# The pooled row's loop in four strips of 128 columns, with mean and variance by one-column products

### What does this kernel compute?

```
x_norm = layer_norm(x, in_gamma, in_beta)
thought = x_norm[:, -1, :] @ agg_w + agg_b            # 16 x 512
for _ in range(4):
    t = layer_norm(thought, pn_gamma, pn_beta)
    t = gelu(t @ d1_w + d1_b)                         # 16 x 2048
    thought = thought + (t @ d2_w + d2_b)
broadcast = (thought @ bc_w + bc_b)[:, None, :]
gate = sigmoid(x @ gate_w + gate_b)                   # 1600 x 512
out = layer_norm(x + gate * broadcast, out_gamma, out_beta)
```

### What does the change do?

The groups of 32 output partitions no longer hold partial sums of all 512 columns. Group j now holds strip j, the output columns 128 j to 128 j + 127, summed over all inputs, so each product has four times as many matmuls of 128 columns. The sum over groups (`add_parts`) goes, and so do its copies. The thought, its carry and the bias stay in strips, 128 partitions x 128 columns, and one transpose turns them. The mean comes from each strip's own mean by a one-column product with a matrix `spread` of quarters; the variance from the strips' variances and squared deviations by a second such product. The broadcast product is turned by one transpose and finished by one DVE operation. The two bias rows are loaded by eight transfers instead of two. The evictions and normalisations of the gate's input, and the gate products, are dealt out in another order.

```diff
-            def add_parts(i):
-                pe.wait_ge(down_kept, i + 1)
-                pe.matmul(ps_pv[0:B, :], pick[:, :], parts, start=True, stop=True).then_inc(th_ready, 1)
+            def spread_mean(i):
+                pe.wait_ge(th_mv_made, i + 1)
+                pe.matmul(mean_all, spread, th_mv[:, 0:1], start=True, stop=True).then_inc(th_mean_done, 1)
+
+            def spread_var(i):
+                pe.wait_ge(th_spread_made, i)
+                pe.matmul(var_all, spread, th_spread[:, :], start=True, stop=True).then_inc(th_var_done, 1)
+
+            def in_strips(bank, parts):
+                for n, (t, w) in enumerate(parts):
+                    for j in range(KD):
+                        mm = pe.matmul(bank[32 * j:32 * j + 32, 0:P], t, w[:, j * P:(j + 1) * P], start=(n == 0),
+                                       stop=(n == len(parts) - 1))
+                return mm
...
             def think(s):
...
-                for i in range(KD):
-                    pe.wait_ge(hid_ready, 2 * s + i // 2 + 1)
-                    for j in range(FJ):
-                        mm = pe.matmul(ps_s[32 * j:32 * j + 32, 1, :], hid_t[:, KD * i + j, :], d2[:, KD * j + i, :],
-                                       start=(i == 0), stop=(i == KD - 1))
-                mm.then_inc(down_done, 1)
...
+                down = [(hid_t[:, KD * i + j, :], d2[:, KD * j + i, :]) for i in range(KD) for j in range(FJ)]
+                for h in range(2):
+                    pe.wait_ge(hid_ready, 2 * s + h + 1)
+                    for n8, (t, w) in list(enumerate(down))[8 * h:8 * h + 8]:
+                        for j in range(KD):
+                            mm = pe.matmul(ps_s[32 * j:32 * j + 32, 1, 0:P], t, w[:, j * P:(j + 1) * P],
+                                           start=(n8 == 0), stop=(n8 == 15))
+                mm.then_inc(down_done, 1)
+                if s == STEPS - 1:
+                    gate_products(3, 28, 4)
+                    return
                 if half == 0:
-                    turn_x2(n, 3)
-                else:
-                    gate_products(n, 26, 4)
-                add_parts(s + 1)
-                if half == 0:
-                    gate_products(n, 0, 17)
+                    gate_products(n, 0, 4)
+                    spread_mean(s + 2)
+                    gate_products(n, 4, 3)
+                    spread_var(s + 2)
+                    gate_products(n, 7, 12)
                 else:
-                    gate_products(n, 30, 18 if n == 2 else 6)
+                    gate_products(n, 28, 4)
+                    spread_mean(s + 2)
+                    gate_products(n, 32, 3)
+                    spread_var(s + 2)
+                    gate_products(n, 35, 13)
...
-            for k in range(KD):
-                mm = pe.matmul(ps_s[32 * k:32 * k + 32, 0, :], th_t[:, k, :], bc[:, k, :], start=True, stop=True)
-            mm.then_inc(up_done, 1)
-
-            gate_products(3, 39, 4)
+            in_strips(ps_s[:, 0, :], [(th_t[:, k, :], bc[:, k, :]) for k in range(KD)]).then_inc(up_done, 1)
+
+            gate_products(3, 36, 3)
             pe.wait_ge(up_kept, 2 * STEPS + 1)
-            for m in range(KD):
-                mm = pe.matmul(ps_pv[:, m * B:(m + 1) * B], hid[:, m * P:(m + 1) * P], pick[:, :], start=True,
-                               stop=True)
-            mm.then_inc(bc_done, 1)
-            gate_products(3, 43, 5)
+            pe.transpose(ps_pv[:, 0:P], hid[:, 0:P], ident[:, :]).then_inc(bc_done, 1)
+            gate_products(3, 39, 9)
...
+            def measure(i):
+                wait_apart("dve", dve, th_ready, i)
+                dve.bn_stats(th_st[:, :], thought).then_inc(th_st_made, 1)
                 wait_apart("dve", dve, th_st_made, i + 1)
                 dve.bn_aggr(th_mv[:, :], th_st[:, :]).then_inc(th_mv_made, 1)
-                dve.wait_ge(th_mv_made, i + 1)
-                dve.tensor_scalar(th_var[:, :], th_mv[:, 1:2], scale, eps, ALU.mult, ALU.add).then_inc(th_var_ready, 1)
+                dve.wait_ge(th_mean_done, i)
+                dve.tensor_tensor(th_dev[:, :], th_mv[:, 0:1], mean_all, ALU.subtract).then_inc(th_dev_made, 1)
+                dve.wait_ge(th_dev_made, i)
+                dve.scalar_tensor_tensor(out=th_spread[:, :], in0=th_dev[:, :], scalar=th_dev[:, 0:1],
+                                         in1=th_mv[:, 1:2], op0=ALU.mult, op1=ALU.add).then_inc(th_spread_made, 1)
+                dve.tensor_copy(th_mean[:, :], mean_all).then_inc(th_mean_kept, 1)
+                dve.wait_ge(th_var_done, i)
+                dve.tensor_scalar(th_var[:, :], var_all, 1.0, EPS_IN, ALU.mult, ALU.add).then_inc(th_var_ready, 1)
...
-                dve.tensor_tensor(parts, ps_s[:, 1, :], carry, ALU.add).then_inc(down_kept, 1)
+                dve.tensor_tensor(thought, ps_s[:, 1, 0:P], carry, ALU.add).then_inc(th_ready, 1)
```

More of the change, by code:

```diff
@@ L127, in xattn_ffn @@
         warm = sb("warm", [1, 2])
-        minus_half = sb("minus_half", [L, B])
+        minus_half = sb("minus_half", [P, B])
         vecs = sb("vecs", [P, 5, KD])
@@ L144, in xattn_ffn @@
         row_inv = sb("row_inv", [L, 2, 8])
[L145 to L148, removed]
+        th_st = sb("th_st", [P, 6])
+        th_mv = sb("th_mv", [P, 2])
+        th_dev, th_spread, th_mean, th_var, th_rstd = (
+            sb(n, [P, 1]) for n in ("th_dev", "th_spread", "th_mean", "th_var", "th_rstd"))
+        half_bc_b = sb("half_bc_b", [P, KD])
         o_sum, o_minus, o_squares, o_var, o_rstd = (
@@ L194, in xattn_ffn @@
         probs = [c_arena[0:L, KD * M + i * UNIT:KD * M + (i + 1) * UNIT] for i in range(2)]
-        hid = parts = c_arena[:, 0:D]
+        hid = c_arena[:, 0:D]
         z_t = c_arena[:, D:D + FS * B]
-        carry = c_arena[:, 800:800 + D]
-        thought = carry[0:B, :]
+        carry, thought, normed_strips, d2_strips = (c_arena[:, 800 + i * P:800 + (i + 1) * P] for i in range(4))
         hid_t = c_arena[:, 800 + D:800 + D + FS * 32].rearrange("p (f n) -> p f n", f=FS)
@@ L204, in xattn_ffn @@
         last_row, th_norm = stage[0:B, 0, :], stage[0:B, 1, :]
-        d2_rows = stage[0:B, 3, :]
+        spread = stage[:, 2, 0:P]
         gamma_row, beta_row = (w_arena[0:L, i * D:(i + 1) * D] for i in range(2))
@@ L221, in xattn_ffn @@
         hid_bank = [ps_pt[:, 0, :], ps_pv]
+        turned_strips = ps_pt[:, 1, 0:P].rearrange("p (k n) -> p k n", k=KD)
+        mean_all, var_all = ps_pv[:, 0:1], ps_pt[:, 0, 0:1]
         open_bank = [ps_tr, ps_pv, ps_pt[:, 0, :], ps_pt[:, 1, :]]
@@ L266, in xattn_ffn @@
             sem(n) for n in ("th_ready", "th_st_made", "th_mv_made", "th_var_ready", "th_rstd_ready", "th_normed"))
+        th_dev_made, th_spread_made, th_mean_kept, th_mean_done, th_var_done, spread_made = (
+            sem(n) for n in ("th_dev_made", "th_spread_made", "th_mean_kept", "th_mean_done", "th_var_done",
+                             "spread_made"))
         th_kept = sem("th_kept")
-        (tht_done, tht_scaled, tht_ready, up_done, up_kept, upt_done, z_ready, hid_ready, down_done,
-         down_kept) = (sem(n) for n in (
+        (tht_done, tht_scaled, tht_ready, up_done, up_kept, upt_done, z_ready, hid_ready, down_done) = (sem(n) for n in (
              "tht_done", "tht_scaled", "tht_ready", "up_done", "up_kept", "upt_done", "z_ready",
-             "hid_ready", "down_done", "down_kept"))
+             "hid_ready", "down_done"))
         bc_done, bc_ready = sem("bc_done"), sem("bc_ready")
@@ L436, in _ @@
             sp.wait_ge(low_made["fg"], KD)
-            sp.wait_ge(hid_zeroed, 3)
-            for dst, name in ((thought, "agg_b"), (d2_rows, "d2_b")):
-                sp.dma_start(dst, a[name].to_broadcast([B, D])).then_inc(bias_row_loaded, 16)
+            sp.wait_ge(hid_zeroed, 2)
+            for dst, name in ((carry, "agg_b"), (d2_strips, "d2_b")):
+                for j in range(KD):
+                    sp.dma_start(dst[32 * j:32 * j + 32, :], a[name][:, j * P:(j + 1) * P].to_broadcast([32, P])
+                                 ).then_inc(bias_row_loaded, 16)
             sp.wait_ge(done["o"], KD * NG)
@@ L864, in turn_thought @@
                 wait_apart("pe", pe, th_normed, i + 1)
-                for k in range(KD):
-                    t = pe.transpose(ps_pt[:, 1, k * B:(k + 1) * B], th_norm[:, k * P:(k + 1) * P], ident[0:B, 0:B])
-                t.then_inc(tht_done, 1)
-            def add_parts(i):
-                pe.wait_ge(down_kept, i + 1)
-                pe.matmul(ps_pv[0:B, :], pick[:, :], parts, start=True, stop=True).then_inc(th_ready, 1)
+                if i:
+                    t = pe.transpose(ps_pt[:, 1, 0:P], normed_strips, ident[:, :])
+                else:
+                    for k in range(KD):
+                        t = pe.transpose(ps_pt[:, 1, k * 32:k * 32 + B], th_norm[:, k * P:(k + 1) * P],
+                                         ident[0:B, 0:B])
+                t.then_inc(tht_done, 1)
```

(175 more changed lines are left out.)

3 lines of the change are left out of this document (1 added, 2 removed).

### What does the profiler show before the change?

The page is one execution under the profiler, slowest core; times in us unless marked ns, Lnnn a source line. Parts: engine busy times, 40 slices in busy tenths (PEclk is TensorE's granted clock), DMA queues, the critical chain, the costliest instruction groups (busy, mean ns, idle before and its releaser), DMA issues.

```text
span 400.1 us, 7907 instructions
## 1 busy us (share of the span) xinstructions
PE 354.2 (89%) x2975; PEld 276.3 (69%) x2976; DVE 265.3 (66%) x522; ACT 179.2 (45%) x384; POOL 116.2 (29%) x123
## 2 busy tenths in 40 slices
PE   1999989999999999999999999799999999984541
PEld 0687877789788799789689888699755365342320
DVE  1767888308898346899453988865367456138996
ACT  1375555631654432564441456721141122139892
POOL 1220623162424030434130243802000100008784
PEclk9999999999999999999999999999999999996555
DMA  6965040000020000020000011193750000101333
GB/s 220 336 160 123 4 180 2 1 2 2 2 75 0 2 1 0 0 74 0 0 0 2 2 56 52 28 393 116 309 219 2 2 0 2 41 2 42 87 98 103
DMA packets 6850, 27.36 MB, mean 68 GB/s; under 512 B 1190, under 2 KB 1318, under 8 KB 5278
## 3 DMA queue, kind: packets, MB, share of 16 engines
q1 hardware_dynamic: 6814, 26.90, 19.9%
HBM read 23.58 MB, written 3.28 MB: 67 GB/s over the span
## 4 chain that ended last, share of the span: by engine, by line
PE 59%; DVE 16%; ACT 13%; issue 8%; POOL 3%; DVEq 0%; DMA 0%; ACTq 0%; POOLq 0%
PE ps_mm L487 34%; PE ps_mm L858 5%; PE ps_heads L910 4%; PE ps_heads L886 3%; PE ps_heads L621 3%; DVE kv_arena L1487 3%; DVE probs_t L1485 2%; ACT c_arena L1320 2%; DVE probs_t L1495 2%; ACT kv_arena L1088 2%; ACT kv_arena L1045 2%; PE ps_pv L635 2%; ACT kv_arena L1079 2%; DVE kv_arena L1841 2%; PE ps_heads L607 1%
## 5 line engine op out<-in xcount | busy, mean ns | idle before, releaser
L1902 POOL TENSOR_TENSOR kv_arena<-kv_arena,probs_t 100x720 f32<-100x720 f32 x32 | 45.6, 1427 | 76.8 <-DVE probs_t L1500 75.6
L1079 ACT ACTIVATE kv_arena<-kv_arena 100x720 f32<-100x720 f32 x32 | 25.6, 801 | 62.1 <-DVE kv_arena L1487 62.1
L487 PE MATMUL ps_mm<-c_arena,wkv_arena 128*128 128x360 f32 x128 | 43.1, 475 | 0.0
L1870 POOL TENSOR_TENSOR ctx_l<-c_arena,ctx_h 128x384 fp32r<-128x384 f32 (+5 forms) x24 | 16.0, 696 | 56.4 <-ACT ctx_h L1056 56.4
L1495 DVE TENSOR_REDUCE probs_t<-kv_arena 100x8 f32<-100x720 f32 x32 | 28.7, 896 | 4.0 <-ACT kv_arena L1079 4.0
L1485 DVE TENSOR_REDUCE probs_t<-ps_heads 100x8 f32<-100x720 f32 x32 | 28.9, 902 | 3.7 <-PE ps_heads L607 3.6
L487 PEld LDWEIGHTS ps_mm<-c_arena,wkv_arena 128*128 128x128 f32 x128 | 23.1, 192 | 11.1 <-issue 1.3
L1487 DVE TENSOR_TENSOR kv_arena<-ps_heads,probs_t 100x720 f32<-100x720 f32 x32 | 29.0, 908 | 1.1
L1508 DVE SCALAR_TENSOR_TENSOR t_arena<-t_arena,ps_mm 128x400 f32<-128x400 f32 x16 | 9.1, 570 | 30.2 <-PE ps_mm L487 30.2
L621 PE MATMUL ps_heads<-ident,kv_arena 100*90 100x100 f32 x256 | 27.4, 249 | 0.8 <-DVE kv_arena L1487 0.4
L1088 ACT ACTIVATE kv_arena<-ps_heads 90x800 f32<-90x800 f32 x32 | 26.6, 830 | 3.0 <-PE ps_heads L621 2.9
(11 more groups left out here) (197 smaller groups left out, 865.4 us busy)
## 6 DMA issues: line engine op xcount, KB each, us to landing
w_arena<-in_d SPq DMA_DIRECT2D x2, 2048.0 KB, 8.0
kv_arena<-in_d SPq DMA_DIRECT2D x2, 2048.0 KB, 11.2
out<-kv_arena SPq DMA_DIRECT2D x16, 200.0 KB
c_arena<-in_ctx_tail SPq DMA_DIRECT2D x4, 720.0 KB, 5.0
x<-in_x SPq DMA_DIRECT2D x1, 2400.0 KB
wkv_arena<-in_wk SPq DMA_DIRECT2D x1, 1024.0 KB, 5.2
a_arena<-in_wq SPq DMA_DIRECT2D x1, 1024.0 KB, 9.9
stage<-in_wv SPq DMA_DIRECT2D x1, 1024.0 KB, 9.9
```

The source lines that it names most:

```text
L487: mm = pe.matmul(ps_mm[bank][0:rows, 0:cols], lhs, rhs, start=(n == 0), stop=(n == len(mats) - 1))
L1079: act.activation(w, w, ACT.Exp, scale=SCALE).then_inc(raised, 1)
L1870: s = pool.tensor_tensor(low, raw, high.bitcast(F32), ALU.subtract)
L1902: pool.tensor_tensor(w, w, inv, ALU.mult).then_inc(divided, 1)
```

### How long did it take before?

| what | value |
|---|---|
| median of three runs | 402.28 us (401.84 to 402.5) |
| profiled execution: its time / its span | 401.86 us / 400.1 us |
| PE busy | 354.2 us, 89% |
| PE weight loads busy | 276.3 us, 69% |
| DVE busy | 265.3 us, 66% |
| ACT busy | 179.2 us, 45% |
| POOL busy | 116.2 us, 29% |
| TensorE busy from 287 to 359 us | 69.39 us of 72.00 |
| share of PE in the chain that ended last | 59% |

### What happened to the run time?

Run time went down by 0.83%.

| what | before | after |
|---|---|---|
| median | 402.28 us (401.84 to 402.66, 5 runs) | 399.13 us (398.43 to 400.19, 5 runs) |
| ratio to before | 1 | 0.9917, 95% interval 0.9901 to 0.9933 |
| profiled execution: its time / its span | 401.86 / 400.1 us | 398.43 / 396.6 us |

What follows compares the result with a forecast made beforehand. TensorE was taken to bound the kernel where the change acts. The terms -5.8 - 0.7 - 0.7 - 0.9 - 0.9 + 0.8 + 3.6 + 1.4 = -3.2 us gave 399.1 us, range 396.5 to 401.8 us.

Steps and rivals of the forecast that it cites:

- The main mechanism: From 285 to 357 us TensorE is nearly always busy, so its own time, new queue waits and the end's order count.
- The main cause: Loop: five pick products (sums over groups) of 1.03 us removed with their own idle time, -5.8 us.
- One for one: Loop: the five removed pick products of 1.03 us come off TensorE's time in full, within the -5.8 us.
- Short matmuls side by side: Down product: 64 matmuls of 128 columns instead of 16 of 512 cost +0.2 us a step, +0.8 in all.
- The strongest way to slower: Down products: weight loads not hidden behind 128 columns, four products cost 6 us more, time 405 us; slower 0.09.
- One-column products: Eight added, each with two loads of 0.12 us and about 0.2 us for the stream's break: +3.6 us.
- The waits for the mean: Each mean product waits for three DVE operations, about 0.35 us beyond what four gate products cover: +1.4 us.
- The step that failed: Steps with few gate products: the vector engine's 512-column operations shrink, taking about 0.9 us off waits.
- The turns: Wide transposes replace sets of four small ones: -0.7 us.
- The broadcast's turn: Seven of eight records of this transpose go, whose loads alone take 0.97 us: -0.7 us.
- The end: Nine gate products instead of five follow the broadcast's turn; ScalarE's 1.18 us raise stops delaying the last eviction: -0.9 us.

### Why was the prediction right, and where its terms missed?

The forecast was 399.1 us (396.5 to 401.8) for a kernel of 402.28, with faster at 0.80; 399.13 was measured. The main mechanism, that TensorE's own time counts where gate products fill its waits, was right. That the total came within 0.03 us is luck: one term had the wrong sign and two waits were left out, about 3 us too little in all, and removed work that was under-priced and added work that was over-priced made up for it.

**The main cause.** TensorE is the bound, and the sum over the four groups, a product of 16 rows by 512 columns at five places, stood on its path. Five such products put back into the changed kernel as idle work raised its ratio to before from 0.9917 to 1.0044, 5.1 us, 1.0 us each. The prediction took 5.8 us for them with their idle time. Held against the stream of gate products, which start 0.182 us apart, the five cost 6.7 us in the trace before: each pushed the next gate product back by 1.06 to 1.42 us, waits of 0.45 us at two places included, and the one behind that by 0.1 us more. What replaced them, four pairs of one-column products with their waits, cost 4.6 us by the same measure.

**One for one, with an exception.** The prediction took the product's time off the path everywhere. With the sum taken over a quarter of the columns in the kernel before, 2.3 us were saved of the 3.2 us that the products lost. In two of the five places the next gate product then waited 0.45 us for an eviction by the vector engine. The change also moves that eviction forward, so that it runs beside the down product (it starts at 301.79 us, the product at 301.31), and after the change no gate product waits for it. So the removal and the new dealing of the transposes belong together.

**Short matmuls side by side.** The prediction allowed 0.2 us a step for four times as many matmuls; it was 0.07 (3.70 us for 128 records, 3.63 for 32). The strongest way to slower, loads that are not hidden, did not happen. The recorded weight loads of the four down products rose from 4.5 to 13.8 us, beside 14.8 us of matmuls, and added 0.07 us a step at most. The Trainium skill's page "TensorEngine Tiling (Array Packing)", section "Key Properties", says that different tiles can load weights and multiply in parallel; this trace agrees, with 0.029 us per record in four column groups, loads included.

**One-column products.** The term was 0.45 us each, 3.6 us in all. A pair with three gate products between takes 1.27 us where the gate products alone take 0.55, so 0.72 us a pair and 2.9 us in all. The waits for the mean were taken at 1.4 us and were a little less: three of 0.38 or 0.39 us and one of 0.07, 1.2 us in all. Idle time is counted from the modelled end of the product before; from gate product to gate product, products and waits together come to 4.6 us, where 5.0 was taken.

**The step that failed: shorter vector operations take 0.9 us off the waits.** The prediction expected the shorter operations of the vector engine to shorten TensorE's waits by 0.9 us. But the trace before had only 1.3 us of waits in the loop: 0.9 us ahead of sums over groups, of which the 5.8 us already held 0.65, and 0.4 us for the hidden row (the 2048 values between the up and the down product). So part of the gain was counted twice. The two waits of 0.45 us went with the products that had waited. And the first step's down product waits 1.14 us for the hidden row, where it waited 0.25. Two row statistics stood on the vector engine ahead of the bias addition, behind evictions that had been moved forward. With them moved behind it, the waits for the hidden row fell from 1.3 to 0.4 us and the ratio from 0.9917 to 0.9895, though the intervals overlap. So where 0.9 us was to come off, waits for the hidden row grew by 0.9 us. Besides, turns of the gate's input waited 0.23 us in two steps for ScalarE's eviction of a gate, a wait that the sum did not have.

**Left out of the sum: the loads.** The bias rows are eight transfers instead of two, which take 3.8 us to issue on a queue where the last rows' transfer stands behind them. TensorE waited 0.75 us for those rows. With the rows' transfer put ahead of the bias transfers the wait was gone, but the time did not tell (ratio 0.9908 against 0.9917): the first down product took 0.7 us longer in that trace. How much the wait costs stays open.

**The turns (transposes of the thought) were under-sized.** Four small transposes became one wide one at five places. At three of them the set pushed the next gate product back by 0.44 us and the wide one by 0.03; at the two where other transposes follow it was 0.44 and 0.12. That is 1.9 us where 0.7 was taken. The broadcast's turn went from 0.87 to 0.11 us, near the 0.7 us forecast.

**The end.** At the end more gate products stand behind the broadcast's turn, so that ScalarE's raise (its scaling of a batch's gates by the broadcast row) no longer delays its last eviction of a gate. The term was 0.9 us; that eviction follows its product 0.85 us sooner (0.38 us against 1.23). With seven and five gate products around the broadcast's turn in place of three and nine, it followed 0.88 us later. So the order gave 0.5 us, and the rest is put down to the shorter chain of operations before the raise, which no run changed alone. The times alone do not resolve it (0.9921 against 0.9917).

**The account.** Held against the stream of gate products, the loop lost 6.7 us of sums over groups, 1.9 us of turns of the thought and 0.8 us of the broadcast's turn. It gained 4.6 us of one-column products with their waits, 0.3 us of down products, 0.9 us of waits for the hidden row and 0.5 us of waits for gates' evictions. That is 3.1 us of the 3.52 us that it became shorter from step to step; 0.4 us stays unresolved.

### What carries over to other kernels?

Where TensorE is the bound and other products fill the waits, price a reduction across partitions by its columns and remove it by laying the output out so that no sum is left; here 64 matmuls of 128 columns in four groups of output partitions took 3.70 us, 16 of 512 took 3.63. Then look at what the removed product had covered on the other engines, for it can come back as a wait: in the kernel before, 0.9 of 3.2 us did. And when work is moved forward on an engine, follow what stands behind it in the same queue, with the transfers too.

### What did the runs show of the hardware?

- Four groups of 32 output partitions take 128-column fp32 matmuls at 0.029 us per record with a weight load for each (3.70 us for 128). The Trainium skill's page "TensorE: Matmul & The Clock Gate", section "Back-to-back issue gap", gives about 81 ns per matmul for a stream of loads and 128-column matmuls; that would be 10.4 us for 128 by an estimate from that page. The measured 3.70 us decides: its figure does not hold for these matmuls in separate column groups.
- One transpose of 128 x 128 took 0.11 us of the chain, four of 16 x 128 took 0.35 (one weight load against four). Between gate products the first added 0.03 us to the spacing, the four 0.44.
- Eight transfers of 16 KB took 3.8 us to issue, two of 32 KB about 0.8 us. The 32 KB of rows issued right behind them and a 1 MB transfer landed in 5.0 us, against 3.7 us before.
